# Gate-weight sums in the value stage, four more tiles turned by DMA, another queue for the other sums, and a new order at both ends

## The edit

- In the V stage VectorE sums the absolute values of gate units 0 to 3 (eight half sums), which SyncE loads into a free part of V's memory; ScalarE then sums two units in each of tiles 0 to 9 only.
- ScalarE's sum units are loaded from GpSimd's queue, for tile t+1 behind GpSimd's product of tile t (for t of 2 and more).
- The probabilities of tiles 8 to 11 are turned by DMA and not on TensorE.
- Start: the cosines are loaded by SyncE; four of VectorE's eight maxima of W move behind the scales; the first head of G waits for less; Wo's first transposes are split, and their copies come later.
- End: the last tile has one maximum of 1,024 columns in place of two of 512, one instruction less in the chain of scalars, and its two halves are made integers by ScalarE and VectorE in quarters. In the second tile ScalarE opens the gate before it makes the integers.

```diff
-TURNED = (0, 1, 2, 3, 12, 13)
+TURNED = (0, 1, 2, 3, 8, 9, 10, 11, 12, 13)
+NS = 2 + 2 * TB
+NG = 4
...
+        first_units = [vaf[:, 9216 + 2048 * u:10240 + 2048 * u] for u in range(NG)]
...
-            return GA[:, 1, 0:2, 0, :] if t < TB else GA[:, 1, 2 * (t % 2):2 * (t % 2) + 2, 2, :]
+            return GA[:, 1, 0:2, 0, :] if t < TB else GA[:, 1, 2 * (t % 2):2 * (t % 2) + 2, t // TB - 1 if t >= NM * TB else 1, :]
+
+        def sum_source(t):
+
+            return (GATE, t + 2) if t < 2 else (MATS[(t - 2) // TB + 1], (t - 2) % TB)
+
+        def sum_columns(m):
+
+            return NU + NG if m == GATE else NU
...
+                    sp.dma_start(cos_sb, cos_t[0:P]).then_inc(l_cos, 16)
...
+            sp.wait_ge(cq_done, H)
+            sp.wait_ge(s_kvT, 1)
+            for u in range(NG):
+                sp.dma_start(first_units[u].rearrange("p (a d) -> p a d", a=2), gw_u[u]).then_inc(l_gs[u], 16)
...
-            def load_sums(t):
-
-                for i in range(2):
-                    if t:
-                        sp.wait_ge(u_sum, 2 * t + i - 1)
-                    load_unit(unit_s, MATS[t // TB], i, t % 2, t % TB // 2, l_us)
...
-            sp.wait_ge(v_done, NJ)
-            load_sums(0)
...
-                if t + 1 < NM * TB:
-                    load_sums(t + 1)
...
-                    if young(t, NT - 1) or q == 0:
-                        sp.wait_ge(f_hq, 2 * t + q + 1)
-                    else:
-                        sp.wait_ge(f_hl, 1)
+                    sp.wait_ge(f_hq, 2 * t + q + 1)
+                    if not young(t, NT - 1):
+                        sp.wait_ge(f_hl, q + 1)
...
+            def load_sums(t):
+
+                m, n = sum_source(t)
+                for i in range(2):
+                    if t:
+                        pool.wait_ge(u_sum, 2 * t + i - 1)
+                    if m == OUT:
+                        pool.dma_start(unit_s[:, i, :], ow_u[n, i]).then_inc(l_us[i], 16)
+                    else:
+                        pool.dma_start(unit_s[:, i, :].rearrange("p (a d) -> p a d", a=2),
+                                       (gw_u, vw_u)[m][2 * n + i]).then_inc(l_us[i], 16)
...
+                if t < 2:
+                    load_sums(t + 1)
...
                 pool.wait_ge(a_rec, t + 1)
                 p = prob[:, s, :].rearrange("p (h l) -> p h l", h=H)
                 pool.tensor_tensor(p, p, rsum[:, s, :].unsqueeze(2).to_broadcast((P, H, L)), ALU.mult).then_inc(a_prob, 1)
+                if 2 <= t < NS - 1:
+                    load_sums(t + 1)
...
+            pool.wait_ge(v_done, NJ)
+            load_sums(0)
...
-            act.dma_start(cos_sb, cos_t[0:P]).then_inc(l_cos, 16)
...
-            act.wait_ge(s_scl, 2)
+            act.wait_ge(s_scl, 1)
...
-                if n == 3:
-                    wo_copy(0)
-                    wo_copy(1)
+                if n in (7, 9):
+                    wo_copy(n // 2 - 3)
...
+                if j == NG and f == 1:
+                    act.wait_ge(s_gs, 2 * NG)
                 act.activation(VA[:, 2 * f:2 * f + 2, 0, j, :], v_bank(j, f)[:, :, :], ACT.Copy,
...
-                    if t == 2 and 0 in TURNED:
-                        act.wait_ge(l_p[s], 32)
+                    if t == 2 or TB < t - 1 < NM * TB - 1 and t - 2 in TURNED:
+                        act.wait_ge(l_p[s], 32 * turned_count(t - 2))
                     act.activation(prob_parts(t)[:, 0, :], prob[:, s, :], ACT.Copy).then_inc(a_pTh, 2)
                     return
...
-                if 3 < t < NM * TB:
+                if 3 < t < NS:
...
-                if old(t, 1):
+                if old(t, 2):
                     hidden_whole(t - 1, 1 - s, i - 1 + s)
                 open_gate(t, s, 2)
                 open_gate(t, s, 3)
+                if not old(t, 2) and old(t, 1):
+                    hidden_whole(t - 1, 1 - s, i - 1 + s)
...
+            def turn_wo(h, ms=range(DM)):
+
+                if h < 2:
+                    pe.wait_ge(t_copied, H)
+                    pe.wait_ge(w_copied, NJ)
+                    for m in ms:
                         pe.wait_ge(l_wo[m], 16)
-                if h >= 2:
+                else:
                     pe.wait_ge(woT_copied, h - 1)
-                for m in range(DM):
+                for m in ms:
                     mm = pe.transpose(B45[h % 2][:, m * P:(m + 1) * P], wo_sb[:, m, h * P:(h + 1) * P], ident[:, :])
-                mm.then_inc(woT_done, 1)
-
-
-            pe.wait_ge(t_copied, H)
-            pe.wait_ge(at_copied, NJ)
-            pe.wait_ge(w_copied, NJ)
+                if DM - 1 in ms:
+                    mm.then_inc(woT_done, 1)
+
             for h in range(H):
+                pe.wait_ge(t_copied, 2 if h == 0 else H)
                 if h % 4 == 0:
...
-                if h == 1:
-                    turn_wo(0)
-                    turn_wo(1)
+                if h in (1, 3):
+                    for e in range(2):
+                        turn_wo(e, (range(DM - 1), (DM - 1,))[h // 2])
...
-                pe.wait_ge(u_sum, 2 * TB * (b + 1))
+                pe.wait_ge(u_sum, 4 + 2 * TB * b)
...
-                pe.matmul(B7[:, 0:NU], ones[:, :], wsum[:, MATS[b], :], start=True, stop=True).then_inc(u_gsum, 1)
+                else:
+                    pe.wait_ge(s_gs, 2 * NG)
+                n = sum_columns(MATS[b])
+                pe.matmul(B7[:, 0:n], ones[:, :], wsum[:, MATS[b], 0:n], start=True, stop=True).then_inc(u_gsum, 1)
...
+            def largest_w(j):
+
+                dve.wait_ge(w_copied, j + 1)
+                largest(mx_cq[:, 1, j:j + 1], W_sb[:, 2 * j:2 * j + 2, :].rearrange("p h n -> p (h n)"))
...
-                    dve.wait_ge(w_copied, j + 1)
-                    largest(mx_cq[:, 1, j:j + 1], W_sb[:, 2 * j:2 * j + 2, :].rearrange("p h n -> p (h n)"))
+                    if j < 4:
+                        largest_w(j)
...
+                dve.wait_ge(m_done, parts - 1)
+                dve.tensor_reduce(mx[:, 2 * i + 1:2 * i + 2], (mx_wq, mx_wo)[i][:, :], X, ALU.max).then_inc(s_mx, 1)
                 dve.wait_ge(m_done, parts)
                 dve.tensor_reduce(mx[:, 2 * i:2 * i + 1], mx_cq[:, i, :], X, ALU.max).then_inc(s_mx, 1)
-                dve.tensor_reduce(mx[:, 2 * i + 1:2 * i + 2], (mx_wq, mx_wo)[i][:, :], X, ALU.max).then_inc(s_mx, 1)
...
-                link(dve.tensor_tensor(b, mxa[:, 2 * i:2 * i + 1], mxa[:, 2 * i + 1:2 * i + 2], ALU.mult))
-                link(dve.tensor_scalar(b, b, 1e-30, None, ALU.max))
+                link(dve.tensor_scalar(b, mxa[:, 2 * i:2 * i + 1], mxa[:, 2 * i + 1:2 * i + 2], 1e-30, ALU.mult, ALU.max))
                 link(dve.tensor_scalar(p.bitcast(I32), b.bitcast(I32), 0x7F800000, None, ALU.bitwise_and))
                 link(dve.reciprocal(r, p))
+                dve.tensor_scalar(scl[:, i:i + 1], r, BS[i], None, ALU.mult).then_inc(s_scl, 1)
                 dve.tensor_scalar(scl[:, 2 + i:3 + i], p, 1 / (BS[i] * undo), None, ALU.mult).then_inc(s_scl, 1)
-                dve.tensor_scalar(scl[:, i:i + 1], r, BS[i], None, ALU.mult).then_inc(s_scl, 1)
...
-            bound(0, 2 * NJ + 4)
+
+            bound(0, 2 * NJ)
             scale(0, XS)
-            dve.wait_ge(s_scl, 2)
+            dve.wait_ge(s_scl, 1)
...
+                if n in (9, 13, 17, 21):
+                    largest_w((n + 7) // 4)
...
+
+            def half_sum(n):
+
+                u, half = n // 2, slice(512 * (n % 2), 512 * (n % 2) + 512)
+                dve.wait_ge(l_gs[u], 16)
+                dve.tensor_reduce(wsum[:, GATE, n:n + 1], first_units[u][:, half], X, ALU.add,
+                                  apply_absolute_value=True).then_inc(s_gs, 1)
 
             for j in range(NJ - 2):
                 v_low_part(j, 0)
                 if j < 2:
                     dve.wait_ge(l_xf[j], 16)
                     stats(j, j)
+                if j < NG:
+                    half_sum(2 * j)
                 v_low_part(j, 1)
                 if j in (0, 2):
                     norm(j // 2, j // 2)
                 if j in (1, 3):
                     x_low(j // 2, j // 2)
+                if j < NG:
+                    half_sum(2 * j + 1)
             v_low_part(NJ - 2, 0)
...
-                    if not young(t, NT - 1):
-                        dve.wait_ge(f_hr, 2 * NT)
-                        dve.wait_ge(l_hT[s][1], 16 * (NT // 2 - 1))
-                        dve.tensor_scalar(hq[:, s, 1024:2048], hid[:, s, 1024:2048], -ROUND, None, ALU.add).then_inc(f_hl, 1)
...
+            def floor_last():
+
+                dve.wait_ge(f_hm, 2 * NT - 1)
+                dve.tensor_scalar(ah[:, 1, 0:1], hm[:, 1, 0:1], EPS, None, ALU.max).then_inc(f_hs, 1)
+
+            def quantise_last():
+
+                n = 4 * (NT - 1)
+                dve.wait_ge(f_hm, 2 * NT)
+                dve.wait_ge(f_hs, n + 1)
```

(85 more changed lines are left out.)

## The program it belongs to

```python
def attention(hidden_q, kv_c, Wq, w_kc_q, w_kc_kv, W_qr, W_kr, Wo):   # 16 heads, 64 keys
    q_big = einsum('bshk,hkq->bshq', (hidden_q @ Wq.T) by heads, w_kc_q)
    kv_rope = kv_c * cos + rotate_half(kv_c) * sin
    q_r = einsum('bshq,hqr->bhsr', q_big, W_qr)
    k_r = einsum('bld,hdr->bhlr', kv_rope, W_kr)
    attn = softmax(einsum('bhsr,bhlr->bhsl', q_r, k_r), axis=-1)
    ctx_c = einsum('bhsl,bld->bhsd', attn, kv_rope)
    return einsum('bhsd,hkd->bshk', ctx_c, w_kc_kv) by rows @ Wo.T

def bit_linear(x, w, b):
    gamma_x = max(max|x| over the row, 1e-5)
    x_dq = clip(round(x * 127 / gamma_x), -128, 127) * gamma_x / 127
    gamma_w = max(mean|w| over the whole matrix, 1e-5)
    w_dq = clip(round(w / gamma_w), -1, 1) * gamma_w
    return x_dq @ w_dq.T + b

# x (4, 512, 512); gate_w, val_w (2048, 512); out_w (512, 2048)
x = x + tanh(g_xattn) * attention(layernorm(x), ctx, ...)
h = silu(bit_linear(layernorm(x), gate_w, gate_b)) * bit_linear(layernorm(x), val_w, val_b)
x = x + tanh(g_ffn) * bit_linear(h, out_w, out_b)
```

## The kernel as it stood

| what | value |
|---|---|
| time, median of 3 runs | 474.58 us (473.39 to 476.14) |
| the profiled execution's own time | 475.37 us |
| its span | 473.6 us |
| TensorE matmuls busy | 461.3 us, 97% |
| VectorE busy | 388.1 us, 82% |
| ScalarE busy | 298.6 us, 63% |
| GpSimd busy | 126.6 us, 27% |
| granted TensorE clock | at full speed in all 40 slices |
| DMA engines busy in slices 5 to 8 (47 to 95 us: 11.84 us each) | 0, 0, 0, 0 and then 5 tenths in the ninth |
| DMA engines busy in slices 12 to 23 (130 to 272 us) | 9 tenths in ten of them, 8 in two |
| DMA queues | the hardware queues alone move data |

### One profiled run, no edit

How to read it: one execution, slowest core, us unless ns; L and a number is a source line. 1 busy time by engine, 2 the same in 40 slices (tenths; PEclk the granted TensorE clock), 3 DMA queues, 4 the chain that set the end, 5 groups by cost and what they waited for, 6 DMA issues and landing times.

```text
span 473.6 us, 7117 instructions
## 1 busy us (share of the span) xinstructions
PE 461.3 (97%) x2342; PEld 227.3 (48%) x2342; DVE 388.1 (82%) x725; ACT 298.6 (63%) x426; POOL 126.6 (27%) x199
## 2 busy tenths in 40 slices
PE   7997999999999999999999999999999999999996
PEld 6775785434444444544444443344444444444442
DVE  2378677668967899999999978999998988888883
ACT  3665997765667778888887547554654455554440
POOL 0000000002222222222244311445444444443510
PEclk9999999999999999999999999999999999999999
DMA  8998000057699999999889964333434344333444
GB/s 256 335 390 331 0 1 1 3 176 265 159 250 255 226 310 257 260 250 244 236 157 222 205 142 60 59 69 65 103 86 91 87 94 89 80 80 82 103 68 111
DMA packets 124606, 74.06 MB, mean 156 GB/s; under 512 B 100384, under 2 KB 107040, under 8 KB 124064
## 3 DMA queue, kind: packets, MB, share of 16 engines
q1 hardware_dynamic: 123744, 73.36, 61.5%
q10 hardware_dynamic: 832, 0.33, 0.3%
HBM read 45.61 MB, written 4.19 MB: 105 GB/s over the span
## 4 chain that ended last, share of the span: by engine, by line
PE 87%; DVE 5%; DMA 4%; ACT 2%; issue 1%; SPq 1%; ACTq 0%; POOL 0%; DVEq 0%
PE B L1010 24%; PE B L949 17%; PE B L919 13%; PE B L1035 12%; PE B L892 6%; PE B L861 4%; DMA RA<-RA 3%; PE B L1002 2%; PE B L933 2%; PE B L846 1%; PE B L803 1%; PE B L796 1%; DMA VA<-rope_cos 1%; PE B L784 1%; DVE mx_wq L1087 1%; ACT GA L555 1%
## 5 line engine op out<-in xcount | busy, mean ns | idle before, releaser
L1010 PE MATMUL B<-GA,RA 128*128 128x512 bf16 x512 | 116.4, 380 | 0.0
L949 PE MATMUL B<-VA,RA 128*128 128x512 f16 x384 | 85.3, 379 | 1.2 <-DMA RA<-RA 1.0
L919 PE MATMUL B<-GA,RA 128*128 128x512 f16 x384 | 86.1, 379 | 0.3 <-DVE RA L1274 0.3
L1010 PEld LDWEIGHTS B<-GA,RA 128*128 128x128 bf16 x512 | 47.4, 98 | 60.2 <-issue 7.5
L733 ACT ACTIVATE GA<-B,unscale 128x512 f32<-128x512 f32 x64 | 43.2, 686 | 28.4 <-PE B L1010 27.0
L1035 PE MATMUL B<-VA 128*128 128x512 bf16 x256 | 59.8, 379 | 1.0 <-DVE XA L1393 1.0
L919 PEld LDWEIGHTS B<-GA,RA 128*128 128x128 f16 x384 | 37.4, 98 | 46.4 <-issue 2.7
L949 PEld LDWEIGHTS B<-VA,RA 128*128 128x128 f16 x384 | 37.3, 98 | 45.3 <-issue 1.3
L446 POOL TENSOR_TENSOR RA<-RA,rsum 128x1024 f32<-128x1024 f32 x16 | 34.9, 2179 | 90.2 <-DVE rsum L1292 90.2
L1345 DVE SCALAR_TENSOR_TENSOR VA<-B,unscale,GA 128x512 f32<-128x512 f32 x64 | 47.0, 747 | 12.9 <-PE B L1010 10.4
L1035 PEld LDWEIGHTS B<-VA 128*128 128x128 bf16 x256 | 25.0, 98 | 31.5 <-DVE XA L1393 1.5
(11 more groups left out here) (134 smaller groups left out, 664.8 us busy)
## 6 DMA issues: line engine op xcount, KB each, us to landing
RA<-L_ffn_gate_w SPq DMA_DIRECT2D x16, 512.0 KB, 4.5
RA<-L_ffn_out_w SPq DMA_DIRECT2D x16, 512.0 KB, 4.6
RA<-L_ffn_val_w SPq DMA_DIRECT2D x16, 512.0 KB, 5.6
VA<-L_xattn_Wq SPq DMA_DIRECT2D x4, 1024.0 KB, 11.7
XA<-L_xattn_Wo SPq DMA_DIRECT2D x4, 1024.0 KB, 13.7
XA<-x SPq DMA_DIRECT2D x4, 1024.0 KB, 7.9
out<-XA SPq DMA_DIRECT2D x16, 256.0 KB, 2.2
VA<-L_xattn_w_kc_q SPq DMA_DIRECT2D x4, 384.0 KB, 5.8
```

The source lines that it names most:

```text
L919: mm = pe.matmul(B01[:, half, :], xnT[:, s, xp, m, :], GA[:, gp, m, b, 512 * half:512 * half + 512], start=(n == 0), stop=(n == 3 * DM - 1))
L949: mm = pe.matmul(B45[s][:, :], probT[:, s, pp, j, :], VA[:, b, vp, j, :], start=(j == 0 and n == 0), stop=(j == NJ - 1 and n == 2))
L1010: mm = pe.matmul(bank, xqT[:, s, m, :], w[:, c // 2, 2 * (c % 2):2 * (c % 2) + 2, :, m, :], start=(first and m == 0), stop=(not first and ...
```

## On the chip

Run time went up by 8.7%.

| | before | changed |
|---|---|---|
| time, median | 474.64 us (473.39 to 476.14, 4 runs) | 515.74 us (513.66 to 518.32, 4 runs) |
| ratio | | 1.087, 95% interval 1.081 to 1.093 |
| profiled execution, span | 475.37 us, 473.6 us | 515.47 us, 513.7 us |
| mean granted TensorE clock | 1.00 | 0.967 |

The change made the kernel 41 us slower. The page of the changed kernel: busy time by engine, the 40 slices (now 12.84 us each), the new software queue, and the chain of waits by engine.

What follows compares the result with a forecast made beforehand. The prediction took TensorE to bound the kernel, busy 461.3 of 473.6 us. From 474.6 us it took 6.6 of gains and added 0.8 for half sums and 1.4 for GpSimd's loads: 470.2 us, range 465.0 to 480.0.

Steps and rivals of the forecast that it cites:

- the landing of the loads: Loads of ScalarE's next unit from GpSimd's queue: said to take 4.5 us to land, with ScalarE wanting them 2.8 us after GpSimd's product.
- the adverse case: Loads issued only when GpSimd's product is done: each of seven tiles waits about 1.9 us, 13 us in all, about 482 us.
- an average of two cases: Loads from GpSimd's queue: a mean cost of 1.4 us between issue during the product, nothing late, and issue after it.
- the cosines: Cosines issued one or two steps sooner: a gain of about 0.4 us.
- the start of the G stage: Earlier scales and a shorter TensorE wait for the last block of Wo: a gain of 1.5 us.
- the half sums in the value stage: Eight half sums of about 0.7 us on VectorE in the V stage: a cost of 0.8 us of waits.
- the four tiles turned by DMA: Four tiles lose their eight transposes on TensorE, nearer 0.95 us a tile on the chain: a gain of 3.8 us.
- the last tile: At the end, integers in quarters close most of TensorE's 1.02 us idle ahead of the last product: a gain of 0.9 us.

## Looking back

### Why the prediction was wrong

It forecast 470.2 us, in a range of 465 to 480, and the kernel took 515.7.

**Main cause.** GpSimd issues the loads of ScalarE's next two units only behind its product of the softmax. The sums of those units stand ahead of the next exponential in ScalarE's order, and the next product needs that exponential: the load became part of a loop that runs once a tile. In the changed kernel the loop takes about 8.4 us plus the landing, which is 6.2 to 12.4 us on the chain (9.0 on average over the six turns between the seven products, with 8.2 of rest), so these products lie 17.2 us apart and not the 11.25 us that TensorE needs. With the loads given back to SyncE's queue at their old place the kernel took 469.3 us and not 515.7; issued by GpSimd but ahead of the product it took 475.5; issued from a hardware queue but behind the product, 506.6. The loads' move costs 46.5 us, of which the moment is 37 to 40 and the queue 6 to 9. The same move alone, made in the kernel before, took it from 473.9 to 536.7 us.

**The step that failed: the landing of the loads.** The prediction took 4.5 us from the profile's page, the median of the gate units' loads (4.6 for the output units, 5.6 for the value units). But ScalarE sums two units a tile and the loop waits for the second, and this one already took 6.2 us on average in the kernel before (4.6 to 7.6, tiles 3 to 11). There they went out 9.7 us ahead of their use (issued at 208.55 us, summed from 218.24), and the DMA engines were 99% busy over the tile. Issued behind the product, they set out together with SyncE's transposes and unit loads, and the second one took 9.5 us on average over seven tiles, up to 12.4; and for much of the loop's other 8.4 us the engines had little to do (38% busy from 210 to 220 us, 79% over the 20.0 us tile). The 5 us between 9.5 and 4.5, seven times, are 35 us: about what lies between the adverse case that the prediction described (482 us) and the measured 515.7. With SyncE's other loads cut to an eighth the mean landing fell from 9.5 to 7.1 us and the time to 496.1 us, so that 2.4 us of each landing are shown to come from shared traffic. This is in line with the Trainium skill, "DMA: Bandwidth & Descriptors", section "Issuing engines are not separate DMA queues": loads started by any engine run on the same 16 DMA engines and interleave.

**The step behind it: an average of two cases.** The prediction saw both cases, nothing late or 13 us and 482 us, and put 1.4 us between them, a tenth of the 13; and its range ended at 480 us, short of its own adverse case. Most of the question could be read ahead: the product ends at 203.98 us, the sum starts at 206.77, and no load of this size in that trace landed in under 3.3 us, so only an issue during the product could be in time, while every queue of this program works in order. In the changed kernel the loads indeed went out at the product's end (product 195.37 to 197.64 us, issue row at 197.59) and not during it. The adverse case had the wait right for its landing: it took 1.9 us a tile, and the loop gives 8.4 + 4.5 - 11.25 = 1.7 us with 4.5 us of landing (2.8 with 5.6). It was too small by the landing alone: with the measured ones it is 6 us a tile.

**GpSimd's queue.** With the issue ahead of the product no case was foreseen in which it costs; it costs 6.2 us against SyncE's (475.5 and 469.3), with one tile's loads still issued behind the product. Issuing one load of a gate or value unit takes 0.75 us of GpSimd (median), where ScalarE's queue takes 0.43 us. The Trainium skill, "DMA: Bandwidth & Descriptors", section "Latency and other measured facts", gives about 1 us to the first byte for a load issued by GpSimd and about 0.6 us for the hardware path; no run here shows the first byte. Where the 6.2 us fall is read from the trace only, and the cause stays open: TensorE waits 0.7, 1.9 and 1.3 us for DMA transposes of probabilities, 3.8 us in all, where it waits 1.7 us with SyncE's loads.

**The gains.** Without the loads' move the forecast is 474.6 - 6.6 + 0.8 = 468.8 us, and the kernel with SyncE's loads took 469.3. That the two agree is partly luck: against the kernel before on the same chip (473.9 us) the gain is 4.6 us, where the prediction had 5.8. By terms, from one profiled execution of each kernel (spans 473.6 and 467.0 us, compared at like instructions of TensorE): the cosines gave 0.75 us and not 0.4; the start of the G stage 1.1 and not 1.5; the half sums in the value stage cost 0.2 and not 0.8; the four tiles turned by DMA gained 1.9 to 2.0 and not 3.8 us (with them back on TensorE the kernel took 471.3 us), as TensorE now waits up to 1.2 us at a time for the transposes; the last tile gave about 0.5 and not 0.9. These terms come to 4.1 us. Two further differences were not foreseen: 1.3 us between the scores of tile 2 and the transposes of tile 7, and 1.0 us around the second feed-forward tile, where ScalarE now opens the gate first. Neither was tried by itself, and they need not be gains: eight other executions of the kernel before spanned 471.8 to 472.4 us, so that 1.2 to 1.8 of the 6.6 us between the two spans can belong to the one execution that was profiled.

**The clock.** The granted clock fell from 2.4 GHz towards the lower of its two levels, 1.2 GHz, around TensorE's idle stretches (mean 0.65 in 210 to 220 us, where TensorE worked for 2.3 us), and TensorE's busy time rose from 457.0 us (SyncE's loads) to 470.3. In the loop it is an effect and costs nothing: the chain between the seven products holds no row of TensorE, and the clock is 1.00 with SyncE's loads and 0.992 to 1.00 with GpSimd's loads issued ahead. Behind the loop it costs a little: the product with V at 256.78 us stands on the chain and takes 7.30 us (granted clock 0.70 from 250 to 260 us), where the next one takes 5.19.

### What to carry to other kernels

Before a load is moved behind an operation, walk from that operation to the load's user and on to the operation's next turn; if the path closes, its whole length, landing included, must be under the tile's time of the engine that bounds. Take for the landing not the median of the profile's page but what it will be among the transfers that start at the same moment. And where two cases stand far apart, decide between them from the rows, rather than pay a mean of both.

### What the runs showed of the hardware

- Loads of 512 KB landed in 3.3 to 7.6 us where SyncE issued them early (kernel before), in 5.4 to 12.4 us from GpSimd's queue behind its product (changed kernel), in 4.0 to 9.7 us from GpSimd's queue mostly ahead of it, and in 3.9 to 12.4 us from ScalarE's queue behind the product.
- GpSimd's DMA instruction occupies GpSimd: 0.58 us for an output unit, 0.75 us for a gate or value unit (medians), in order behind its product.
- DMA busy share of 99% over a whole tile did no harm while each load went out 9.7 us ahead; 79% with late loads went with a tile 8.75 us longer (20.0 against 11.25 us).
